# An attention and feed-forward kernel on one core: attention's parts at longer lags, GpSimd's wide operations ordered behind VectorE's products, loops unrolled

**Trace summary.** The page is one execution under the profiler, slowest core; times in us unless marked ns, Lnnn a source line. Parts: engine busy times, 40 slices in busy tenths (PEclk is TensorE's granted clock), DMA queues, the critical chain, the costliest instruction groups (busy, mean ns, idle before and its releaser), DMA issues.

```text
span 476.3 us, 7462 instructions
## 1 busy us (share of the span) xinstructions
PE 324.7 (68%) x2236; PEld 213.1 (45%) x2236; DVE 366.0 (77%) x660; ACT 312.1 (66%) x461; POOL 210.8 (44%) x191
## 2 busy tenths in 40 slices
PE   2987965665676673599999999999000000799996
PEld 1766644554465452244444433333000000688886
DVE  5999676789999998345665499999969888665652
ACT  2676657788778765345554699999579995634310
POOL 5777540696766664000000177777748773000000
PEclk9999996999888988599999999999655555799999
DMA  8860051544433402000000033500606001143432
GB/s 321 336 263 0 2 176 54 173 166 147 177 130 135 165 11 89 0 1 0 0 0 0 0 133 139 219 38 0 265 0 237 28 0 38 52 139 128 146 119 88
DMA packets 13319, 49.00 MB, mean 103 GB/s; under 512 B 1584, under 2 KB 3312, under 8 KB 11760
## 3 DMA queue, kind: packets, MB, share of 16 engines
q1 hardware_dynamic: 13296, 48.73, 27.6%
HBM read 33.98 MB, written 14.75 MB: 102 GB/s over the span
## 4 chain that ended last, share of the span: by engine, by line
PE 32%; DVE 26%; ACT 15%; issue 13%; POOL 5%; DMA 5%; DVEq 1%; SPq 1%; ACTq 0%; POOLq 0%
PE psum L1074 15%; PE psum L1107 14%; POOL head_gain L596 5%; ACT arena L842 5%; DMA arena<-x 5%; ACT arena L868 4%; DVE umax L1446 4%; DVE gsmax L1471 3%; DVE arena L1297 3%; DVE sumsq L1302 2%; DVE wg_area L1476 2%; ACT arena L847 2%; DVE xmax L1351 2%; ACT wg_area L854 1%; DVE arena L1317 1%
## 5 line engine op out<-in xcount | busy, mean ns | idle before, releaser
L633 POOL TENSOR_TENSOR arena<-arena,wg_area 128x1024 int32 x24 | 56.8, 2367 | 101.3 <-DVE wg_area L1476 101.3
L1074 PE MATMUL psum<-arena,wu_parts 128*128 (+1 forms) x288 | 65.9, 380 | 4.3 <-ACT arena L839 3.5
L1107 PE MATMUL psum<-wd_parts,arena 128*128 128x256 f16 x576 | 64.9, 277 | 4.4 <-DVE arena L1589 4.4
L1074 PE MATMUL psum<-arena,wg_area 128*128 (+1 forms) x288 | 65.1, 391 | 3.3 <-DVE arena L1431 3.3
L1107 PEld LDWEIGHTS psum<-wd_parts,arena 128*128 128x128 f16 x576 | 57.2, 99 | 12.2 <-issue 4.7
L1439 DVE TENSOR_REDUCE gmax<-arena (+1 forms) x24 | 29.3, 1220 | 28.5 <-ACT arena L826 28.5
L905 PE MATMUL psum<-ident,red 128*128 128x128 f32 x6 | 2.5, 409 | 70.5 <-DVE red L1409 54.0
L826 ACT ACTIVATE arena<-psum 128x1024 f32 (+1 forms) x24 | 24.6, 1024 | 34.2 <-PE psum L1074 34.2
L1074 PEld LDWEIGHTS psum<-arena,wg_area 128*128 128x128 f16 x288 | 28.8, 100 | 39.5 <-issue 7.3
L1074 PEld LDWEIGHTS psum<-arena,wu_parts 128*128 128x128 f16 x288 | 27.0, 98 | 42.6 <-ACT arena L839 9.2
L893 ACT ACTIVATE arena<-arena,sc 128x1536 int16<-128x1536 int32 x15 | 22.9, 1570 | 32.9 <-DVE arena L1589 27.1
(11 more groups left out here) (154 smaller groups left out, 769.3 us busy)
## 6 DMA issues: line engine op xcount, KB each, us to landing
arena<-running_max SPq DMA_DIRECT2D x16, 512.0 KB, 3.7
up_spill<-arena SPq DMA_DIRECT2D x4, 1536.0 KB, 5.1
arena<-up_spill SPq DMA_DIRECT2D x4, 1536.0 KB, 6.8
arena<-x SPq DMA_DIRECT2D x8, 512.0 KB, 6.2
arena<-ctx_t SPq DMA_DIRECT2D x4, 1024.0 KB, 7.3
arena<-ctx_nat SPq DMA_DIRECT2D x16, 256.0 KB, 4.1
x_spill<-arena SPq DMA_DIRECT2D x8, 512.0 KB, 2.7
arena<-x_spill SPq DMA_DIRECT2D x8, 512.0 KB, 4.2
```

The costliest lines, as they stand in the source:

```text
L633: pool.tensor_tensor(int_pair(c, j), int_pair(c, j), sigq[j], ALU.mult).then_inc(gs_ready, 1)
L1074: last = pe.matmul(bank[ft][:, :], parts[:, wp, k, ft * P:(ft + 1) * P], chunk_xq(c, xp, k), start=(n == 0 and k == 0), stop=(n == 2 and k ...
L1107: last = pe.matmul(bank[t][:, 0:HID], o_parts[v][:, o:o + P], wd_parts[:, wp, k, :], start=(q == 0 and k == 0), stop=(q == 2 and k == FT - 1))
```

**Timings so far.**

| what | value |
|---|---|
| time, median of 3 runs | 479.22 us (475.97 to 481.19) |
| the profiled execution | 478.0 us, span 476.3 us |
| granted TensorE clock, mean over the span | 0.878 of full speed |
| VectorE (DVE) busy | 366.0 us, 77% |
| TensorE (PE) busy | 324.7 us, 68% |
| ScalarE (ACT) busy | 312.1 us, 66% |
| GpSimd (POOL) busy | 210.8 us, 44% |
| products of the attention loop, first to last start | 75.7 to 175.1 us |

**Computes.**

```python
log_fg = jax.nn.log_sigmoid(fg)
cs = jnp.cumsum(log_fg, axis=2)
log_D = jnp.where(ltr, cs - jnp.swapaxes(cs, 2, 3), -jnp.inf) + jnp.swapaxes(ig, 2, 3)
max_log_D = jnp.max(log_D, axis=-1, keepdims=True)
D = jnp.exp(log_D - max_log_D)
qk = jnp.einsum('bhsd,bhtd->bhst', qh, kh) / jnp.sqrt(jnp.float32(DH))
C = qk * D
normalizer = jnp.maximum(jnp.abs(jnp.sum(C, axis=-1, keepdims=True)), jnp.exp(-max_log_D))
h = jnp.einsum('bhst,bhtd->bhsd', C / (normalizer + EPS), vh)      # EPS = 1e-6
mean = jnp.mean(h, axis=-1, keepdims=True)
var = jnp.mean((h - mean) ** 2, axis=-1, keepdims=True)
h_norm = (h - mean) * jax.lax.rsqrt(var + 1e-05)
out = h_norm * outnorm_scale
...
x = x + attention(_layernorm(x), ctx, ctx)
x = x + ffn(_layernorm(x))
```

**Patch.** The parts behind the products move to longer lags: on VectorE the head's scale from 2 to 3 steps, the second statistics from 3 to 4, the shift from 4 to 5, the largest element from 5 to 6; on TensorE turning back from 0 to 1 and the transposes from 3 to 5; ScalarE makes the decays one step ahead. VectorE runs both products of a batch back to back, directly after the normaliser. GpSimd forms the value differences of the next batch once both products are through (a new wait on `c_ready`), with the residual right behind; it also takes over the normaliser's square from ScalarE and the head's variance from VectorE, with constants folded into `turn`, `turn_scaled` and the floors. The shift becomes two one-column `tensor_scalar` operations. The attention programs of SyncE, GpSimd, ScalarE and VectorE are unrolled over all 16 batches; TensorE keeps its loop. The core of the diff:

```diff
+N_UNIT = (DH * LN_EPS) ** 0.5
...
-                                   fill=1.0, base=-(i * DH + DH - 1), pattern=[[0, 1]], channel_multiplier=1).then_inc(turn_step, 1)
+                                   fill=N_UNIT, base=-(i * DH + DH - 1), pattern=[[0, 1]], channel_multiplier=1).then_inc(turn_step, 1)
...
+            pool.tensor_scalar(turn_scaled[:, :], turn_scaled[:, :], DH ** 0.5, None, ALU.mult).then_inc(turn_step, 1)
...
+            def v_differences(n):
+                p, s = n // PAIR % 2, n % 2
+                pool.wait_ge(v_loaded[p], (n // UNROLL + 1) * 32)
+                if n >= 1:
+                    pool.wait_ge(c_ready, 2 * n)
+                if n >= 2:
                     pool.wait_ge(pv_done, n - 1)
-                    apart(pool, n - 1)
-                nat = v_nat[p][:, v % PAIR * 512:(v % PAIR + 1) * 512].rearrange("p (g c) -> p g c", c=DH)
+                nat = v_nat[p][:, n % PAIR * 512:(n % PAIR + 1) * 512].rearrange("p (g c) -> p g c", c=DH)
                 pool.tensor_tensor(v_rel[s].rearrange("p s h c -> p (s h) c")[:, :, 0:DH - 1], nat[:, :, 0:DH - 1],
                                    nat[:, :, DH - 1:DH].broadcast_to([P, HALVES * NH, DH - 1]), ALU.subtract).then_inc(v_ready, 1)
...
-            def gain(n, v):
-                s = v % 2
+            def gain(n):
+                s = n % 2
+                pool.wait_ge(n_ready, n + 1)
+                pool.tensor_tensor(floor_w2[:, s, :], floor_n[:, s, :], floor_n[:, s, :], ALU.mult).then_inc(w2_ready, 1)
+                pool.wait_ge(w2_ready, n + 1)
+                pool.wait_ge(ssq_ready, n + 1)
+                pool.tensor_tensor(head_var[:, s, :], sumsq[:, s, :], floor_w2[:, s, :], ALU.add).then_inc(var_ready, 1)
                 pool.wait_ge(var_ready, n + 1)
-                apart(pool, n + 1)
                 pool.tensor_tensor(head_gain[:, s, :], head_var[:, s, :], minus_half[:, :], ALU.pow).then_inc(gain_ready, 1)
...
-            def step3(b, u):
-                lagging(v_differences, 1, b, u)
-                lagging(gain, 3, b, u)
-                lagging(rstd2, 4, b, u)
-                lagging(residual, 3, b, u)
...
+            v_differences(0)
+            for b in range(BATCH):
+                if b + 1 < BATCH:
+                    v_differences(b + 1)
+                if b >= 3:
+                    residual(b - 3)
+                if b >= 2:
+                    gain(b - 2)
+                if b >= 4:
+                    rstd2(b - 4)
+            residual(BATCH - 3)
+            gain(BATCH - 2)
+            rstd2(BATCH - 4)
+            gain(BATCH - 1)
...
-            def squares(n, v):
+                act.activation(o_t[n % 2], bank[7 * (n % 2)][:, :], ACT.Copy).then_inc(ot_ready, 1)
+            def squares(n):
                 act.wait_ge(n_ready, n + 1)
-                apart(act, n + 1)
-                if due(n):
+                if n >= 1:
                     act.wait_ge(ssq_ready, n)
-                    apart(act, n)
                 act.activation(square.rearrange("p (s h c) -> p s h c", s=HALVES, h=NH), o_of()[:, :, :, 0:DH],
                                ACT.Square).then_inc(sq_ready, 1)
-                act.activation(floor_w2[:, v % 2, :], floor_n[:, v % 2, :], ACT.Square,
-                               bias=col(W_SHIFT), scale=LN_EPS ** 0.5).then_inc(w2_ready, 1)
...
-            def step3(b, u):
-                lagging(decays_low, 0, b, u)
-                lagging(evac_o, 1, b, u)
-                lagging(squares, 2, b, u)
-                lagging(norm2, 4, b, u)
-                lagging(decays_high, 0, b, u)
-                lagging(evac_xnt, 5, b, u)
...
+            decays_low(0)
+            decays_high(0)
+            for b in range(BATCH):
+                if b >= 2:
+                    squares(b - 2)
+                if b + 1 < BATCH:
+                    decays_low(b + 1)
+                if b >= 6:
+                    evac_xnt(b - 6)
+                if b >= 5:
+                    norm2(b - 5)
+                evac_o(b)
+                if b + 1 < BATCH:
+                    decays_high(b + 1)
+            squares(BATCH - 2)
+            norm2(BATCH - 5)
...
             def step3(b, u):
                 lagging(weighted_sum, 0, b, u)
-                lagging(turn_back, 0, b, u)
-                lagging(xn_transposes, 3, b, u)
-            pe.wait_ge(turn_step, 8)
-            over_batches(pe, step3, 3)
+                lagging(turn_back, 1, b, u)
+                lagging(xn_transposes, 5, b, u)
+            pe.wait_ge(turn_step, 9)
+            over_batches(pe, step3, 0, 2)
+            turn_back(BATCH - 1, 3)
+            for n in range(BATCH - 5, BATCH):
+                xn_transposes(n, n % UNROLL)
...
+            dve.wait_ge(m_floor, 1)
+            dve.tensor_scalar(floor_nat[:, :, :], floor_nat[:, :, :], NORM_EPS, N_UNIT, ALU.add, ALU.mult).then_inc(floors_scaled, 1)
+            dve.wait_ge(floors_scaled, 1)
+            def normaliser(n):
+                s = n % 2
                 dve.wait_ge(turned, n + 1)
-                dve.scalar_tensor_tensor(floor_n[:, s, :].rearrange("p (s h) -> p s h", s=HALVES),
-                                         o_of()[:, :, :, DH], -1.0, fl, ALU.mult, ALU.max).then_inc(n_half, 1)
-            def normaliser(n, v):
-                s = v % 2
+                fn = floor_n[:, s, :].rearrange("p (s h) -> p s h", s=HALVES)
+                dve.tensor_reduce(fn, o_of()[:, :, :, DH:DH + 1], AX.X, ALU.max, apply_absolute_value=True).then_inc(n_half, 1)
                 dve.wait_ge(n_half, n + 1)
-                fn = floor_n[:, s, :].rearrange("p (s h) -> p s h", s=HALVES)
-                dve.tensor_tensor(fn, fn, o_of()[:, :, :, DH], ALU.max).then_inc(n_ready, 1)
-            def products(n, v, half):
+                dve.scalar_tensor_tensor(fn, fn, NORM_EPS * N_UNIT, floor_nat[:, :, n * NH:(n + 1) * NH], ALU.add, ALU.max).then_inc(n_ready, 1)
...
-            def head_variance(n, v):
-                s = v % 2
-                dve.wait_ge(ssq_ready, n + 1)
-                dve.wait_ge(w2_ready, n + 1)
-                dve.scalar_tensor_tensor(head_var[:, s, :], sumsq[:, s, :], 1.0 / DH, floor_w2[:, s, :],
-                                         ALU.mult, ALU.add).then_inc(var_ready, 1)
...
+            def stats2(n):
+                s = n % 2
+                if n < BATCH - 2:
                     dve.wait_ge(x1_ready, n + 1)
+                else:
+                    dve.wait_ge(last_x1, n - (BATCH - 3))
                 for half in range(HALVES):
                     last = dve.bn_stats(bn_raw[:, s, half, :], x_of(n, half))
                 last.then_inc(bn2_raw, 1)
...
-            def shift2(n, v):
-                s = v % 2
+            def shift2(n):
+                s = n % 2
                 dve.wait_ge(rstd2_ready, n + 1)
-                dve.scalar_tensor_tensor(shift[:, s, :], mean_var[:, s, :, 0], -1.0, rstd[:, s, :, 0],
-                                         ALU.mult, ALU.mult).then_inc(shift_ready, 1)
...
-            def step3(b, u):
-                lagging(normaliser_half, 2, b, u)
-                lagging(shift2, 4, b, u)
-                lagging(normaliser, 2, b, u)
-                lagging(lambda n, v: products(n, v, 0), 0, b, u)
-                lagging(head_squares, 2, b, u)
-                lagging(head_variance, 2, b, u)
-                lagging(stats2_raw, 3, b, u)
-                lagging(lambda n, v: products(n, v, 1), 0, b, u)
-                lagging(stats2, 3, b, u)
-                lagging(stats2_eps, 3, b, u)
-                lagging(head_scale, 2, b, u)
-                lagging(max_xn, 5, b, u)
-            over_batches(dve, step3, 0, 2)
...
+            for b in range(BATCH):
+                if b >= 2:
+                    normaliser(b - 2)
+                products(b, 0)
+                products(b, 1)
+                if b >= 5:
+                    shift2(b - 5)
+                if b >= 3:
+                    head_scale(b - 3)
+                if b >= 2:
+                    head_squares(b - 2)
+                if b >= 4:
+                    stats2(b - 4)
+                if b >= 6:
+                    max_xn(b - 6)
...
```

More of the change, by code:

```diff
@@ L175, in bass_xattn_ffn @@
         x_res = at(A_X, BATCH * HALVES * HID)
-        SX, INV_X, CG, SG, INV_G, SGK, CU, SU, INV_U, SGS, INV_GS, OUT_SCALE, SO, INV_O, CO, WMUL, WFAC, WP2, SGU, W_SHIFT, LOWEST = range(21)
+        SX, INV_X, CG, SG, INV_G, SGK, CU, SU, INV_U, SGS, INV_GS, OUT_SCALE, SO, INV_O, CO, WMUL, WFAC, WP2, SGU, LOWEST = range(20)
         def col(i):
@@ L247, in bass_xattn_ffn @@
         ssq_ready = sem("ssq_ready")
+        floors_scaled = sem("floors_scaled")
         n_half = sem("n_half")
@@ L442, in load_max, with store_x1 @@
                              rows.rearrange("h s -> (h s)").partition_broadcast(P)).then_inc(max_loaded[u % 2], 16)
[L444 to L458, removed]
-                sp.wait_ge(x1_ready, n + 1)
```

(220 more changed lines are left out.)

13 lines of the change are left out of this document (removed).

**After the run.** The edit saved 2.4% of the run time.

| | before | after |
|---|---|---|
| median | 478.66 us (4 runs, 475.97 to 481.19) | 467.67 us (4 runs, 466.51 to 468.73) |
| ratio after / before | | 0.9762, 95% interval 0.9726 to 0.9798 |
| profiled execution / its span | 478.0 / 476.3 us | 466.5 / 464.8 us |
| VectorE, ScalarE, GpSimd busy | 366.0, 312.1, 210.8 us | 347.9, 308.6, 216.1 us |
| first wide product starts | 75.68 us | 74.96 us |

The change takes 11.0 us off, 2.4%. In the two traces the stretch from the first to the last wide product falls from 95.96 to 80.91 us, 15.1 us less, and the tail from there to the reduction of the maxima grows from 22.02 to 27.52 us, 5.5 us more. With a start that is 0.7 us earlier, 10.3 of the 11.5 us between the spans are made before the feed-forward part.

A forecast was written before the change was run, and what follows sets the result against it. VectorE was taken to set the attention loop's pace, partly by waiting in disguise for GpSimd. 479.2 us minus 13 us in the loop plus 3 us in the tail gave 469 us, range 463 to 477.

The forecast's parts named there:

- two lengths of the same instructions: Attention loop, VectorE: wide product 2.06 us beside GpSimd's value differences, 1.22 early; shift 0.97 against 0.15 us.
- The rival: Attention loop: gain comes from work moved off VectorE, new order and unrolled loops; stated with the experiments, no chance given.
- VectorE's need: Attention loop: VectorE's work per batch falls from 6.7 to about 5.1 us.
- The gain of the loop: Attention loop: some eleven batches drop from 7.02 to 5.8 us each, 11 x 1.2 = 13 us.
- ScalarE's 5.3 us of work: Attention loop: a close next limit, about 5.3 us a batch without the small square, plus waits between its parts.
- the loop normaliser, products, weighted sum, turning back: Attention loop: these parts follow one another, a close next limit that keeps the period from falling as far as VectorE's need.
- The tail: Behind the last product: one more batch of lagging parts, VectorE's share about 4 us, 3 us counted as loss.
- The stages that were taken as untouched: First stage and feed-forward stage, outside the attention loop: claimed untouched by the change.
- The way to the other side: Attention loop: GpSimd's five chained operations hold the period at 7.1 us or more, kernel 484 us; chance of slower 0.08.

**Why the prediction was right, and where its terms were off.**

The main cause: in the attention loop VectorE's operations that read two tensors from SBUF no longer wait for GpSimd's wide ones. The prediction read this from two lengths of the same instructions, and it holds. The wide product fell from 2.06 to 1.22 us; it had waited for the value differences. The shift fell from 0.97 to 0.33 us; it had waited for the residual, since with the value differences alone made narrow it still took 0.98 us, and with both made narrow 0.15 us. With both of GpSimd's wide operations made narrow in the kernel before, and nothing else touched, the time fell from 480.06 to 467.70 us, ratio 0.9725, where the whole change has 0.9762. With the value differences put back beside a product in the kernel after, it took 485.71 us against 480.18 for the kernel before; half of what its batches lost was the products' stall (2.65 against 1.82 us), the rest came with waits behind the value differences, VectorE's shift 0.59 us for GpSimd's power among them.

The rival, that unrolling or moved work brought the gain, is the smaller part. Unrolling alone gave 476.39 us against 480.18 and left the product at 2.05 us. That is 3.8 us beside a whole gain of 11.0 us, and how much of it adds to what the stalls gave was not measured. The variance moved to GpSimd is 0.17 us of VectorE's time a batch in the trace; it was not run alone. Nor were the longer lags, and one of them does something that the prediction, for which VectorE sets the pace, did not name. In the kernel before, GpSimd's gain stood in the path of every batch:

```profile
153.26 0.17 DVE L1308 SCALAR_TENSOR_TENSOR head_var<-sumsq,floor_w 128x8 f32<-128x8 f32 x1
153.61 1.65 POOL L596 TENSOR_TENSOR head_gain<-head_var,minus_half 128x8 f32<-128x8 f32 x1 [2.06 <-DVE head_var L1308]
155.35 0.69 DVE L1317 TENSOR_TENSOR arena<-psum,head_gain 128x512 f32<-128x512 f32 x1 [0.22 <-POOL head_gain L596]
```

VectorE filled all but 0.22 us of that time with other work, so that little of it showed as waiting. With the head's scale one step later the gain has a batch's time to come, and VectorE has no wait for it in the steady stretch.

VectorE's need was put at 5.1 us a batch and is 5.0 (50.87 of 54.00 us busy, times 5.33 us).

The gain of the loop was put too low: the new period was taken too long, and the number of batches too high. The prediction took eleven batches from 7.02 to 5.8 us, 13 us. The trace of before has nine such periods, since its early batches took 5.5 to 5.9 us and the one between 7.3 us, and after the change these nine average 5.44 us: 9 x 1.58 = 14.2 us, and the stretch from the first to the last wide product lost 15.1 us. The 5.8 us came from adding waits to ScalarE's 5.3 us of work, and from the loop normaliser, products, weighted sum, turning back. ScalarE's work was sized well and does stand at the limit, at 52.62 of 54.00 us busy, 5.2 us a batch; with the shift's two operations moved behind the head's scale it was busy for the whole of a 5.26 us period. What failed is the 0.5 us of waits put on top of it: its idle time is 1.4 us in 54.00, some 0.1 us a batch. The loop doesn't bind. It shows in the first batches after the change, where VectorE has little else to do and waits up to 2.2 us for TensorE's turning back:

```profile
86.91 1.82 DVE L1262 SCALAR_TENSOR_TENSOR arena<-arena 128x1024 f32<-128x1024 f32 x2
...
91.53 0.17 DVE L1253 TENSOR_REDUCE floor_n<-psum 128x8 f32<-128x8 f32 x1 [2.20 <-PE psum L999]
...
91.81 1.82 DVE L1262 SCALAR_TENSOR_TENSOR arena<-arena 128x1024 f32<-128x1024 f32 x2
```

There the loop passes a batch every 4.90 us, less than the 5.33 us that VectorE, ScalarE and GpSimd nearly fill. What the new order is worth shows in the kernel before with narrow GpSimd operations: its 512-wide product waited 0.7 us a batch for ScalarE's decays, at a period of 6.2 us. In the kernel after, which makes the decays a step ahead, the wide products lost 0.3 us in all to that wait in ten batches.

The tail was mis-sized the other way. The prediction put VectorE's share of one more batch of lagging parts at 4 us and let 3 us of it count; the tail grew by 5.5 us. From the start of the last wide product to the reduction of the maxima, VectorE's busy time rose by only 1.7 us, from 17.95 to 19.67, but its idle time rose by 3.8 us, from 4.07 to 7.85. The prediction supposed that one more batch of lagging parts would partly fill the waits there; it brought waits of its own. Busy time per engine in the tail, before and after (PE, PEld, DVE, ACT, POOL, then granted clock, DMA share and GB/s):

```profile
171.64:193.66 22.02, 9.32 (x68) 7.34 (x68) 17.95 (x50) 12.65 (x28) 9.94 (x9) 0.83 0.12 48
155.87:183.39 27.52, 11.61 (x77) 8.67 (x75) 19.67 (x61) 12.49 (x24) 13.73 (x18) 0.71 0.13 53
```

VectorE's waits in the tail of the kernel before (total us, times, longest us):

```profile
DVE xmax L1351 <- ACT arena L785: 1.7, 2, 1.0
DVE sumsq L1302 <- ACT arena L765: 1.3, 2, 0.7
```

VectorE's waits in the tail of the kernel after:

```profile
DVE xmax L1310 <- ACT arena L749: 3.6, 4, 1.6
DVE shift L1304 <- POOL rstd L593: 1.5, 1, 1.5
DVE arena L1274 <- POOL head_gain L584: 1.5, 1, 1.5
```

GpSimd's gain and its power for the second layer norm, off the path in the loop, stand on it once there are no more products to run beside them. The waits for ScalarE are for the turned values that come through TensorE, whose granted clock was lower too, 0.71 against 0.83; what that cost was not measured apart.

So two terms were off by about 2 us and 2.5 us with opposite signs, and the forecast of 469 us lay 1.3 us from the measured 467.67. The mechanism was right; that the number came so close is partly luck. The stages that were taken as untouched gave another 0.7 us before the loop and 1.2 us behind it by the two traces, less than the 5.2 us by which the runs of the kernel before differ among themselves. The way to the other side that was named, GpSimd's chain as the new limit at 7.1 us, did not come: GpSimd's work is 5.0 us a batch (50.91 of 54.00 us). It has only 0.3 us to spare, and the run with the value differences put back in another place shows the danger: there VectorE's shift waited 0.59 us a batch for GpSimd's power, and the period was about 7.0 us.

**What to carry to other kernels.**

When one instruction of a fixed shape has two lengths in a trace, look at what the neighbour engine runs at that moment: here one instruction's busy time hid 0.8 us of waiting, and a start aligned with the neighbour's end gave it away. Remove the meeting by order, or by an operation form that does not meet, before trying to shorten anything. Taking a stall away hands over less than its length unless the next engine's work is already there, and longer lags that arrange this are paid for in the tail, in waits more than in work.

**What the runs showed of the hardware.**

The wait goes both ways, and whoever starts first wins. In two early batches of the kernel before, the product came first, and the residual on GpSimd, 1.27 us by itself, took 2.25 and 2.26 us. The second of them:

```profile
101.19 1.23 DVE L1297 SCALAR_TENSOR_TENSOR arena<-arena 128x1024 f32<-128x1024 f32 x1
...
101.29 2.26 POOL L602 TENSOR_TENSOR arena<-arena 128x512 f32 x1 [0.40 <-DVE arena L1317]
```

It ended at 103.55 us, 1.13 us after the product did. From the product at 108.48 us on, GpSimd came first and VectorE waited instead. The period rose from 5.9 to 7.02 us; this set in with the first product after the reduction of the largest element (0.68 us a batch) had entered the loop at 106.84 us, so about 0.7 of the 1.1 us can be that work and the rest the other order. The Trainium skill, SBUF — State Buffer, section "Who interferes with whom", states that a VectorE instruction with two SBUF inputs contends with a GpSimd instruction that reads SBUF, that issue order decides who blocks, and that `tensor_reduce` never contends. The traces agree on all three: 2.06 against 1.22 us for the product, 2.26 us for the residual that came second, and 0.67 us for the sum of squares beside the value differences.

The same page of the Trainium skill, section "Summary: rules for kernel authors", says that of such a pair the second one to issue blocks until the first has finished. The traces do not bear this out for every GpSimd instruction: the length of a GpSimd instruction alone did not decide it here. Its power over 128x8 elements takes 1.65 us, and the products that began beside it (at 145.20 us, with the power running from 144.60 to 146.25 us) took 1.82 us together, no longer than in the first batches of the loop, where GpSimd was idle (1.83 us). What made VectorE wait was the wide operations, with 504 or 512 elements in each partition; where between 8 and 504 elements the wait begins was not tried.
